# A ring of eight expert weights in place of four, behind an attention layer, on one core

**Profiler page.** One profiled execution on the slowest core, in us unless ns is written; L12 is line 12 of the kernel. 1 busy time (PEld: TensorE's weight loads), 2 busy tenths in 40 slices (PEclk: granted clock), 3 DMA queues, 4 the chain that ended last, 5 costly groups with the idle time before them and its releaser, 6 DMA issues. The chain is left out here.

```text
span 1858.3 us, 27650 instructions
## 1 busy us (share of the span) xinstructions
PE 1613.5 (87%) x8677; PEld 1243.6 (67%) x8677; DVE 967.8 (52%) x2221; ACT 758.0 (41%) x1895; POOL 745.3 (40%) x588
## 2 busy tenths in 40 slices
PE   7999998999899989998899899988999867777776
PEld 5777777877777777777777777777777653333332
DVE  3556655556556556565556655655556543223232
ACT  2333335545545545455454545454545411111111
POOL 1000003645545455455554544545545402232232
PEclk9999999999999999999999999999999968888888
DMA  7545443114111111111111111111121037889985
GB/s 266 185 149 174 148 170 107 33 58 154 43 46 56 53 48 43 50 56 47 43 51 59 43 48 47 53 53 42 43 58 44 27 119 235 275 298 298 286 272 144
DMA packets 78703, 205.58 MB, mean 111 GB/s; under 512 B 8491, under 2 KB 34373, under 8 KB 71429
## 3 DMA queue, kind: packets, MB, share of 16 engines
q1 hardware_dynamic: 68702, 184.92, 30.5%
q0 software_dynamic: 7264, 18.09, 4.3%
q10 hardware_dynamic: 2630, 1.43, 0.3%
HBM read 150.52 MB, written 53.90 MB: 110 GB/s over the span
## 5 line engine op out<-in xcount | busy, mean ns | idle before, releaser
L707 POOL TENSOR_TENSOR prob<-prob,rinv 128x1500 f32<-128x1500 f32 x112 | 301.0, 2688 | 395.2 <-DVE rinv L917 395.1
L787 ACT ACTIVATE prob<-bank,negmax 128x375 f32<-128x375 f32 x448 | 256.3, 575 | 417.1 <-DVE negmax L912 417.1
L928 DVE TENSOR_TENSOR ctxTl<-bank,ctxTh 128x512 fp32r<-128x512 f32 (+1 forms) x128 | 78.2, 622 | 321.7 <-ACT ctxTh L799 321.7
L912 DVE TENSOR_REDUCE negmax<-bank 128x1 f32<-128x375 f32 x448 | 224.6, 539 | 16.4 <-PE bank L1284 9.1
L1284 PE MATMUL bank<-w_oh,ctxTh 128*112 128x512 f32 x512 | 215.9, 422 | 9.9 <-DVE x L947 9.8
L922 DVE TENSOR_TENSOR probTl<-bank,probTh 125x512 fp32r<-125x512 f32 x336 | 211.0, 684 | 17.4 <-ACT probTh L794 17.4
L712 POOL TENSOR_TENSOR qpTl<-qpf,qpTh 128x512 fp32r<-128x512 f32 x112 | 144.1, 1286 | 163.7 <-ACT qpTh L816 163.7
L1284 PE MATMUL bank<-w_ol,ctxTh 128*112 128x512 f32 x512 | 205.9, 402 | 0.0
L1284 PE MATMUL bank<-w_oh,ctxTl 128*112 128x512 f32 x512 | 205.7, 402 | 0.0
L794 ACT CAST probTh<-bank 125x512 fp32r<-125x512 f32 x336 | 173.9, 595 | 1.2 <-PE bank L1237 1.2
L1237 PEld LDWEIGHTS bank<-ident,prob 128*125 128x125 f32 x1344 | 163.7, 187 | 11.7
(11 more groups left out here) (144 smaller groups left out, 3004.1 us busy)
## 6 DMA issues: line engine op xcount, KB each, us to landing
w13s<-in_w SPq DMA_DIRECT2D x32, 1536.0 KB, 8.3
qp_rows<-qst SPq DMA_DIRECT2D x32, 896.0 KB, 4.2
qpf<-qp_rows SPq DMA_DIRECT2D x96, 256.0 KB, 2.7
w2s<-in_w SPq DMA_DIRECT2D x32, 768.0 KB, 10.6
f_q<-in_wquery SPq DMA_DIRECT2D x16, 544.0 KB, 3.9
n_rows<-n2w SPq DMA_DIRECT2D x32, 252.0 KB, 2.4
xs<-in_x SPq DMA_DIRECT2D x32, 224.0 KB, 4.3
x<-in_x SPq DMA_DIRECT2D x32, 224.0 KB, 2.6
```

The lines of the kernel that those rows point to most:

```text
L707: nc.gpsimd.tensor_tensor(prob[n % 2][:, :, :], prob[n % 2][:, :, :], rinv[:, n % 2, :].rearrange("s (h l) -> s h l", l=1).broadcast_to([P ...
L787: nc.scalar.activation(prob[n % 2][:, j, :], banks[bank][:, 0:L], ACT.Exp, bias=negmax[:, n % 2, j:j + 1], accum_out=rsum[:, n % 2, j:j + ...
L912: nc.vector.tensor_reduce(negmax[:, n % 2, j:j + 1], banks[bank][:, 0:L], AX.X, ALU.max, negate=True).then_inc(max_done, 1)
L928: last = nc.vector.tensor_tensor(ctxTl[:, c:c + w], banks[bank][:, at:at + w], ctxTh[:, c:c + w].bitcast(F32), ALU.subtract)
```

**Timings so far.**

| what | before |
|---|---|
| median of 3 runs | 1864.15 us (1860.56 to 1864.39) |
| profiled execution | 1860.1 us, span 1858.3 us |
| PE busy in the span | 1613.5 us (87%) |
| the chain that ended last, 1490 to 1860 us | 64.9% scatter (DMA out_rows<-ysum,si), 6.5% issue, 4.7% PE line 1383, 3.3% gather |
| DMA share, 1500 to 1520, 1520 to 1540 us | 0.34, 0.75 |
| DMA share, 1560 to 1800 us, in stretches of 40 us | 0.90, 0.88, 0.92, 0.95, 0.89, 0.89 |
| DMA share, 1830 to 1860 us | 0.37 |
| first and last issue of a w13s load | 426.4 us and 1814.8 us |
| load of w13s, w2s from issue to landing, median | 8.3 us, 10.6 us |

**Reference program.**

```python
x = x + xattn(layernorm(x), ctx_512, ...)        # x: 32 x 112 x 512, ctx: 32 x 375 x 128
# then, with tokens in the order (s, b):
probs = softmax(layernorm(x) @ router_w.T)       # 64 experts
wts, idx = top_k(probs, 8); wts = wts / sum(wts)
# each expert takes its first 64 tokens: xg (64 x 64 x 512)
h = silu(einsum('ecd,efd->ecf', xg, w1)) * einsum('ecd,efd->ecf', xg, v1)   # F = 192
y = einsum('ecf,efd->ecd', h, w2)
x = x + scatter_add(y * wts, tokens)
```

**Modification.** The ring of weights (w13s, w2s) gets eight places. Two are loaded during attention as before, six are asked for when attention ends. The loop over steps is unrolled by eight. The gathered rows keep four places, so a gather is still issued four steps ahead, behind a scatter.

```diff
-RING = 4
+RING = 8
+GR = 4
...
+    def gathered(it, k):
+        return it * (RING // GR) * 16 + k // GR * 16 + 16
...
-        xg = [gm(f"xg{i}", [P, ROW]) for i in range(RING)]
+        xg = [gm(f"xg{i}", [P, ROW]) for i in range(GR)]
...
-        xg_in = [sem(f"xg_in{i}") for i in range(RING)]
+        xg_in = [sem(f"xg_in{i}") for i in range(GR)]
...
             def gather(it, k):
-                u = k % RING
+                u = k % GR
...
-            for k in range(RING):
+            for k in range(GR):
                 gather(0, k)
             with pool.Fori(0, NIT - 1) as it:
                 for k in range(RING):
                     scatter(it, k)
-                    gather(it, k + RING)
+                    gather(it, k + GR)
             for k in range(RING):
                 scatter(NIT - 1, k)
+                if k + GR < RING:
+                    gather(NIT - 1, k + GR)
...
-                    dve.wait_ge(xg_in[k], it * 16 + 16)
+                    dve.wait_ge(xg_in[k % GR], gathered(it, k))
...
-                    pe.wait_ge(xg_in[k], it * 16 + 16)
+                    pe.wait_ge(xg_in[k % GR], gathered(it, k))
```

More of the change, by code:

```diff
@@ L394, in attention_then_experts @@
         idx = em("idx", [P, EP], U32)
-        gi = em("gi", [P, RING], U32)
+        gi = em("gi", [P, GR], U32)
         si = em("si", [P, RING], U32)
@@ L1086, in expert_steps @@
                     p = it * RING + k
-                    dve.wait_ge(xg_in[k], it * 16 + 16)
+                    dve.wait_ge(xg_in[k % GR], gathered(it, k))
                     for a in range(2):
                         h = slice(a * CAP, (a + 1) * CAP)
-                        nc.vector.tensor_copy(wcol[h, k:k + 1], xg[k][h, bass.ds(p * 2 + D + a, 1)])
+                        nc.vector.tensor_copy(wcol[h, k:k + 1], xg[k % GR][h, bass.ds(p * 2 + D + a, 1)])
                     nc.vector.tensor_copy(mine[:, k:k + 1], place[:, bass.ds(p, 1)])
@@ L1349, in expert_steps @@
                     pe.wait_ge(free[bank], placed[bank] + same(it, k))
-                    pe.wait_ge(xg_in[k], it * 16 + 16)
+                    pe.wait_ge(xg_in[k % GR], gathered(it, k))
                     for c in range(DCH):
-                        last = nc.tensor.transpose(banks[bank][:, c * P:(c + 1) * P], xg[k][:, c * P:(c + 1) * P],
+                        last = nc.tensor.transpose(banks[bank][:, c * P:(c + 1) * P], xg[k % GR][:, c * P:(c + 1) * P],
                                                    ident[:, :])
```

**Predicted.** The prediction took the chain of scatters, slowed by weight loads sharing the DMA engines, to bound the expert stage. 15.6 us gained at the end, less 5 and 3 us at the start, gave 1856 us, range 1846 to 1867 us.

**Effect.** The kernel now needs 0.60% more time.

| what | before | after |
|---|---|---|
| median (14 runs each, the same chip) | 1861.71 us | 1872.97 us |
| ratio | | 1.0060, 95% interval 1.0044 to 1.0076 |
| span of the profiled execution | 1858.3 us | 1870.1 us |

What follows compares the result with a forecast made beforehand.

Steps and rivals of the forecast that it cites:

- The chain of scatters sets the pace, and nothing waits for weights: Expert stage: each scatter waits for the one before to land; GpSimd waited 188.9 us for that, nothing for weights.
- A deeper ring doesn't speed up a step while loads run: Expert stage, steps with loads: each still asks for one load, so a step stays at 10.3 us.
- Four more steps run without loads, 15.6 us gained: End of expert stage: last load asked for after step 23, not 27; four steps at 6.4 instead of 10.3 us.
- The loads move into a stretch where the DMA engines are not full: Start of expert stage: four pairs of loads move to where DMA share is 0.56 (1540 to 1560 us), less before.
- The first gather, beside six loads, loses about 5 us: Start of expert stage: first gather took 3.68 us, one beside loads 8.70 us, so about 5 us lost.
- The first scatters lose 3 us more: First steps of expert stage: burst not yet through; slowest scatter 13.17 us against a 10.3 us step, 3 us lost.
- 8 us of forecast gain: Whole kernel: net of the gain at the end and both losses at the start, about 8 us faster.
- The way to the other side that the prediction named: Expert stage: backlog holds, some 8 of 24 steps cost 13.2 us, some 1877 us; slower by over 0.2%: 0.15.

**Why the prediction was wrong.**

The main cause: the DMA engines are the limit of the expert stage while loads run, so a load moved ahead isn't free. In the whole change the four extra loads kept the engines full for the first 120 us (share 0.94 to 1.03), and the chain of gathers and scatters, which runs on the same engines, fell 23.7 us behind by the 21st scatter; the four steps at the end that then run without loads gave 15.0 us back. That is 8.7 us lost in the stage, of 11.3 us by the medians; in the profiles the rest, 3.2 us, lies ahead of the stage and isn't laid to the change. With the new code and the old order of loads the kernel took 1861.5 us, 1.0008 of before (0.9976 to 1.0039), so nothing else in the change costs time that can be measured.

- The chain of scatters sets the pace, and nothing waits for weights. Held: after, GpSimd still waits 180.8 us for scatters to land, against 188.9 us before, and no wait for a weight load is among the waits.
- A deeper ring doesn't speed up a step while loads run. Held: the 12 steps from the 9th scatter to the 21st took 122.7 us, before 121.0 us.
- Four more steps run without loads, 15.6 us gained. Held: 15.0 us came back between the 21st and the 31st scatter.
- The loads move into a stretch where the DMA engines are not full. The stretch was there but too short, and the prediction didn't count it: in the 40 us from the placement's start 15 us were idle. Nor was it emptier just ahead of 1540 us, as the prediction has it: the share was 0.75 from 1520 to 1540 us and 0.56 in the 20 us behind.
- The first gather, beside six loads, loses about 5 us. Nearly held: it took 10.24 us in place of 3.68 us, 6.6 us more, and the first scatter went out 6.2 us later.
- The first scatters lose 3 us more. This step failed, and it turned the sign. Between the first scatter and the 21st the chain lost 17.5 us more. The term was taken from the one slowest scatter before (13.17 us, set against a step of 10.3 us, which holds 0.8 us more than its scatter) and charged once; but with six loads in the queue the scatters land that late until the queue is through: 13.50, 12.58, 12.97 and 13.47 us for the first four, 11.89 and 11.17 us for the next two. So 8 us of forecast gain became 8.7 us of loss in the stage.
- The way to the other side that the prediction named, a backlog beside which every scatter lands about as late as the slowest, 23 us lost over some eight steps and 1877 us in all, was the right mechanism, held to be the unlikely case. In the trace six scatters were slow, the backlog didn't hold through the stage, and 17.5 us were lost.

Where the 23.7 us went is seen by adding up the DMA engines' time from the placement's start to the 21st scatter (queue, packets, MB, share of 16 engines; q1 carries the weights, q0 gathers and scatters). Before, 243.1 us:

```profile
q1 hardware_dynamic: 5919, 54.65, 65.2%
q0 software_dynamic: 4799, 12.32, 20.9%
```

After, 266.8 us:

```profile
q1 hardware_dynamic: 6945, 64.11, 74.3%
q0 software_dynamic: 4800, 12.32, 19.2%
```

Share times length gives the weights 159 us before and 198 us after, gathers and scatters 51 us in both, and leaves 34 and 17 us idle. So the weights took 40 us more, and 17 us of that fell into idle time. Of the 40 us, 27 us are the four loads' 1026 packets at the time that a packet took before (0.43 us on one of 16 engines); the other 12 us come from the packets themselves, which took 0.46 us on the mean of this stretch and 0.50 us while the backlog stood. By this estimate the four loads' bytes alone would have cost less than they gave back, 27 - 17 = 10 us against 15 us; with the slower packets they cost more. This is one profile of each kernel, and what makes a packet slower wasn't isolated.

The other runs agree with this account. With the last four loads held back until the first gathers had landed, the chain was 15.2 us late at the 21st scatter, and the kernel took 1.0012 of the time before (0.9976 to 1.0049). Its line for the same stretch, 258.4 us long:

```profile
q1 hardware_dynamic: 6912, 63.70, 72.6%
```

These are 188 us for the weights at 0.43 us a packet, 29 us more than before, with 19 us idle in place of 34 us: as many extra loads, their packets hardly slower, cost about what they gave back. With only two extra loads (a lead of six) the chain lost 6.6 us, a packet took 0.44 us, and the time stayed the same, 0.9985 of before. With the first four gathers left out and the burst of six kept, the first scatter went out 10.1 us earlier than with the whole change, and by the ninth scatter all but 0.8 us of that was lost again: it matters little whom the loads hit first. There too, with the burst of six, a weight packet took 0.46 us.

Two runs bear on the price where nothing is idle for long. With four extra loads taken together in mid-stage the kernel was 15.5 us slower, which with 15 us given back (an estimate) is 7.6 us a load; spread over steps 8, 12, 16 and 20 it was 11 us slower, 6.5 us a load. The intervals, 5.9 to 9.3 and 5.4 to 7.6 us, don't tell these two apart, and both hold the 6.8 us of engine time that a load took in the kernel before (66.5% of 160 us for 37.18 MB, a load being 2.36 MB).

In the whole change the first gather, asked for behind the whole burst, landed in 10.24 us, while a w13s load of the burst took up to 50.0 us to land. A scatter landed in 4.6 to 5.0 us with no loads beside it, mostly in 8 to 11 us with one load a step, and in 10.3 to 14.1 us with a backlog. The Trainium skill says on the page "DMA: Bandwidth & Descriptors", section "Queues, rings and completion order", that each DMA engine serves the queues it has work for in turn, a packet at a time. The traces agree as far as they go: the transfers of the chain aren't held up until the whole backlog has passed, but each lands later.

**What to carry to other kernels.**

Before a prefetch is made deeper, ask whether anyone waits for it, and price the loads that it moves: their time on the DMA engines, less the idle time in the stretch that they move into, against what the steps that they leave gain. Here that sum alone still promised a few us, and the packets, slower beside a burst of six loads, made it a loss; so a margin as thin as this one is to be measured. Where small transfers on the chain share the engines with bulk loads, as here, a burst is paid for by the chain and not by the loads. Even two extra loads, which mostly fitted the idle stretch, gained nothing that could be measured.

**What the runs showed of the hardware.**

The DMA engines didn't move the same bytes in the same busy time. Of the DMA queues (q1 the weights, q0 gathers and scatters; packets, MB, share of 16 engines), in a stretch of 80 us of the whole change, with the backlog:

```profile
DMA packets 3354, 22.51 MB, mean 281 GB/s; under 512 B 429, under 2 KB 429, under 8 KB 1493
...
q1 hardware_dynamic: 2124, 19.45, 83.1%
q0 software_dynamic: 1226, 3.01, 16.8%
```

In a stretch of 160 us of the kernel before, one load a step:

```profile
DMA packets 7572, 46.05 MB, mean 288 GB/s; under 512 B 1008, under 2 KB 1008, under 8 KB 4058
...
q1 hardware_dynamic: 4010, 37.18, 66.5%
q0 software_dynamic: 3562, 8.87, 22.7%
```

And in 80 us with the last four loads held until the gathers had landed, also with a backlog:

```profile
DMA packets 3754, 25.42 MB, mean 318 GB/s; under 512 B 496, under 2 KB 496, under 8 KB 1660
...
q1 hardware_dynamic: 2394, 22.00, 84.0%
q0 software_dynamic: 1356, 3.37, 18.2%
```

Share x 16 engines x stretch / packets gives the engine time of a weight packet: 0.831 x 16 x 80 / 2124 = 0.50 us with the burst of six, 0.42 us before, 0.45 us with the loads held. With the first gathers left out and the burst kept it was 0.50 us again (82.4%, 2118 packets in 80 us). So a full share of DMA engines stood for 281 GB/s in one kernel and for 318 GB/s in another with a queue about as deep (in these stretches a w13s load took 24.7 and 24.6 us to land, by the median). What makes a packet longer wasn't isolated. At 318 GB/s the 22.51 MB of the whole change would have passed in 71 us and not in 80; this difference is about as large as that between the two kernels' losses at the 21st scatter (23.7 and 15.2 us).
